# Experts' gate and up products with the weights as the loaded operand: results come out transposed, and the loop covers six tiles

## The chip, the core and the metric

The kernel runs on one core of a Trainium2 chip. The metric is the time of one execution on the device, in microseconds (us); the timed runs give a median, and one further execution was recorded by the profiler. Engines are named as in the profile: PE is TensorE (PEld its weight loads, PEldq the instructions that its sequencer executes itself), DVE is VectorE, ACT ScalarE, POOL GpSimd, SP the engine that issues transfers. A matmul first loads a block of 128 x 128 (the loaded operand) and then streams the columns of the other operand past it.

## What is computed

One block of a transformer: attention with a layer norm, then a mixture of experts with a layer norm. The change lies in the experts. Cut to them, for 2048 tokens of width 256:

```python
top_w, top_i = jax.lax.top_k(probs, 2)          # 8 experts, 2 for each token
for e in range(8):
    gate = x @ ws[e, :512, :].T                 # 256 -> 512
    up = x @ ws[e, 512:, :].T
    h = jax.nn.silu(gate) * up
    out = out + combine[:, e:e + 1] * (h @ w2s[e].T)   # 512 -> 256
```

## The kernel before

The kernel runs attention first, then sorts each token's two choices by expert into 39 tiles (`NTILES`) of 128 rows; a table holds the expert and the first slot of every tile. The expert stage is written once per engine, as an own stream of instructions; semaphores order the streams.

For tile `j`: SP loads the tile's token numbers; POOL gathers the rows (`gather`, three buffers) and, two tiles later, adds results into memory (`add_result`, one after the other, each waits until the one before has landed). PE transposes the rows (`rows_T`, four 128 x 128 blocks: 256 columns in two float16 parts, a high and a low one), ACT copies them out of PSUM (`columns`). PE forms gate and up (`half`): the token block is the loaded operand, 512 weight columns stream by, and the sum runs over two halves of the depth (`KC`) and three products of the parts (high x high, high x low, low x high), 6 matmuls in each half. ACT applies silu, DVE multiplies (`scalar_tensor_tensor`, line 1170) into `HH`, which has tokens on the partitions. PE transposes `HH` (`hidden_T`, four float32 blocks), DVE copies it (line 1174) to `HT`, and PE multiplies it with the second weights (`down`, float32, shown as 8 matmuls of 256 columns). ACT scales the result by the token's weight (`result`).

On PE the order of a tile is gate(j), rows_T(j+1), up(j), down(j-1), hidden_T(j). All experts' weights lie in SBUF. Which expert a tile has is known only at run time: `expert(j)` loads its number into a register, and every weight address is computed from it by a register instruction. The first three tiles stand ahead of a loop, the loop (`Fori`) covers three tiles a pass, and the last three stand behind it; a pass looks up the expert of the tile before it again.

Of the kernel before, what the change touches and what calls it, by code (L numbers as in the profile page):

```python
# [28 lines left out]
ALU = mybir.AluOpType  # L29
ACT = mybir.ActivationFunctionType  # L30
AX = mybir.AxisListType

P = 128
B, T, E = 4, 512, 256
# [4 lines left out]
KC = E // P  # L39
# [8 lines left out]
NX, FF, TOPK = 8, 512, 2  # L48
REGION = NTOK
NTILES = NTOK * TOPK // P + NX - 1  # L50
TRIO = 3
# [6 lines left out]
UNIT = FF  # L58
# [24 lines left out]
def block_kernel(nc, x, xT, w_attn, b_attn, w_proj, b_proj, router_wT, w1T, w2T, cos_sin, cf, cb, kones, tokid, unused, out):  # L83
    ctx = ExitStack()
    with ctx:
        def sb(name, shape, dt=F32):
            return ctx.enter_context(nc.sbuf_tensor(name, shape, dt))

        def sem(name):
            return ctx.enter_context(nc.semaphore(name))  # L90
# [13 lines left out]
        w1h = W1[:, :].bitcast(F16)  # L104
        W2 = sb("W2", [P, 4 * NX * E])
        CF = sb("CF", [P, cf.shape[1]])
        ident = CF[:, 0:P]
# [18 lines left out]
        CW = sb("CW", [P, 1])  # L126
# [7 lines left out]
        PT = [sb(f"PT{n}", [P, 2 * T]) for n in range(NTG)]  # L134
# [42 lines left out]

        XG = [PT[0][:, 256 * n:256 * n + 256].bitcast(F16) for n in range(3)]
        XGT = [PT[1][:, 256 * n:256 * n + 256].bitcast(F16).rearrange("p (r k t) -> p r k t", r=2, k=KC) for n in range(3)]
        SIL, HH = PT[2][:, 0:512], PT[2][:, 512:1024]  # L180
        HT = PT[3][:, 0:512].rearrange("p (k t) -> p k t", k=4)
        YS = [PT[4][:, 256 * n:256 * n + 256] for n in range(3)]
        IDXA = sb("IDXA", [P, NTILES, 2], I32)
        NF = sb("NF", [P, NX])
# [11 lines left out]
        bank = [PS[:, n, :] for n in range(8)]  # L196
# [188 lines left out]
        def after(first, *waits):  # L385

            if not first:
                for eng, which, value in waits:
                    settle(eng, which, value)

        def settle(eng, which, value):

            if not isinstance(value, int):
                value = eng.to_reg(value)
                eng.wait_ge(which, 1)
            eng.wait_ge(which, value)
# [686 lines left out]
            mm(MISC[:, 0:NX], onesb, MRUN[:, :], start=True, stop=True).then_inc(s["cnt"], 1)  # L1083


        f = {n: sem("c_" + n) for n in ("xt", "xgt", "g", "u", "sil", "h", "th", "ht", "yp", "ys")}
        s_idx, s_g = ([sem(f"s_{n}{q}") for q in range(TRIO)] for n in ("idx", "xg"))
        s_acc = sem("s_acc")
        NTRIO = NTILES // TRIO
        G, U, XP, HP, YP = bank[0], bank[1], bank[2], bank[3], bank[4]  # L1090
        XPh = XP.bitcast(F16)

        def nth(j):

            return 16 * (j // TRIO + 1)
# [41 lines left out]
        @block.scalar  # L1137
        def _(act):
            def columns(j):
                act.wait_ge(f["xt"], j + 1)  # L1140
                act.activation(XGT[j % TRIO].rearrange("p r k t -> p (r k t)"), XPh[:, 0:2 * E], ACT.Copy).then_inc(f["xgt"], 1)  # L1141

            def silu(j):
                act.wait_ge(f["g"], j + 1)
                act.activation(SIL, G, ACT.Silu, scale=CW[:, :]).then_inc(f["sil"], 1)

            def result(j):
                act.wait_ge(f["yp"], j + 1)
                act.wait_ge(s_idx[j % TRIO], nth(j))
                if j >= TRIO:  # L1150
                    act.wait_ge(s_acc, (j - TRIO + 1) * 16)
                act.activation(YS[j % TRIO], YP[:, 0:E], ACT.Copy, scale=IDXA[:, j, 1:2].bitcast(F32)).then_inc(f["ys"], 1)  # L1152

            columns(0)
            for j in range(NTILES):
                if j + 1 < NTILES:
                    columns(j + 1)
                silu(j)
                if j:
                    result(j - 1)  # L1160
            result(NTILES - 1)

        @block.vector
        def _(dve):
            for j in range(NTILES):
                dve.wait_ge(f["sil"], j + 1)
                dve.wait_ge(f["u"], j + 1)
                if j:
                    dve.wait_ge(f["th"], j)
                dve.scalar_tensor_tensor(HH, U, CW[:, :], SIL, ALU.mult, ALU.mult).then_inc(f["h"], 1)  # L1170
                dve.wait_ge(f["th"], j + 1)
                if j:
                    dve.wait_ge(f["yp"], j)
                dve.tensor_copy(HT.rearrange("p k t -> p (k t)"), HP).then_inc(f["ht"], 1)  # L1174

        @block.tensor
        def _(pe):
            mm = nc.tensor.matmul

            def expert(j):  # L1180
                return pe.value_load(TAB[0:1, 1, bass.ds(j, 1)], min_val=0, max_val=NX - 1)

            def rows_T(i, q, j):

                pe.wait_ge(s_g[q], i * 16 + 16)
                after(isinstance(j, int) and j == 0, (pe, f["xgt"], j))
                for k in range(2 * KC):
                    last = nc.tensor.transpose(XPh[:, k * P:(k + 1) * P], XG[q][:, k * P:(k + 1) * P], IDH[:, :])  # L1188
                last.then_inc(f["xt"], 1)

            def half(j, q, e, dst, n, done, used):

                after(isinstance(j, int) and j == 0, (pe, used, j))
                for k in range(KC):
                    for x_part, w_part in ((0, 0), (0, 1), (1, 0)):
                        at = (e + k * NX) * (4 * UNIT) + (2 * n + w_part) * UNIT
                        last = mm(dst, XGT[q][:, x_part, k, :], w1h[:, bass.ds(at, UNIT)], start=(k == x_part == w_part == 0), stop=(k == KC - 1 and x_part == 1))  # L1197
                last.then_inc(done, 1)

            def gate(j, q, e):  # L1200
                pe.wait_ge(f["xgt"], j + 1)
                half(j, q, e, G, 0, f["g"], f["sil"])

            def up(j, q, e):
                half(j, q, e, U, 1, f["u"], f["h"])

            def hidden_T(j):
                pe.wait_ge(f["h"], j + 1)
                after(isinstance(j, int) and j == 0, (pe, f["ht"], j))
                for k in range(FF // P):  # L1210
                    last = nc.tensor.transpose(HP[:, k * P:(k + 1) * P], HH[:, k * P:(k + 1) * P], ident)  # L1211
                last.then_inc(f["th"], 1)

            def down(j, e):
                pe.wait_ge(f["ht"], j + 1)
                after(isinstance(j, int) and j == 0, (pe, f["ys"], j))
                for k in range(FF // P):
                    last = mm(YP[:, 0:E], HT[:, k, :], W2[:, bass.ds((e + k * NX) * E, E)], start=(k == 0), stop=(k == FF // P - 1))  # L1218
                last.then_inc(f["yp"], 1)

            def trio(i, last=False):
                e_before = None
                for q in range(TRIO):
                    j = i * TRIO + q
                    e = expert(j)
                    gate(j, q, e)
                    if q < TRIO - 1:
                        rows_T(i, q + 1, j + 1)
                    elif not last:
                        rows_T(i + 1, 0, j + 1)  # L1230
                    up(j, q, e)
                    if q:
                        down(j - 1, e_before)
                    elif not (isinstance(j, int) and j == 0):
                        down(j - 1, expert(j - 1))
                    hidden_T(j)
                    e_before = e

            pe.wait_ge(s["tab"], 1)
            pe.wait_ge(s_w, 16 * (FF // P))  # L1240
            pe.wait_ge(s["lo"], NUNIT)
            pe.wait_ge(s["exp"], NU * NTG)
            pe.wait_ge(s["Sf"], NU * NSG)
            rows_T(0, 0, 0)
            trio(0)
            with pe.Fori(1, NTRIO - 1) as i:
                trio(i)
            trio(NTRIO - 1, last=True)
            down(NTILES - 1, expert(NTILES - 1))


        d = {n: sem("d_" + n) for n in ("stat", "var", "ve", "rs", "nm", "out")}
# [114 lines left out]
```

## Time and profile before

| | |
|---|---|
| median of 3 timed runs | 561.28 us (557.98 to 562.72) |
| the profiled execution's own time | 557.21 us |
| its span in the trace | 555.4 us |
| PE busy | 446.0 us (80%), 2887 matmuls |
| PEld busy | 271.6 us (49%) |
| DVE busy | 296.2 us (53%) |
| ACT busy | 271.6 us (49%) |
| POOL busy | 195.1 us (35%) |

The busy shares are averages over stages that differ: attention up to some 300 us, the expert stage from 325 to about 528 us, and the last normalisation. Register, branch and semaphore instructions are not counted as busy; a query by source line lists them with their first and last start. A matmul's recorded time holds its way through the array, so matmuls overlap; their pace is read from the chain of waits, which counts from start to start.

### The profile page before, as it was taken

The page shows a single profiled execution, that of the slowest core. Times are in us where ns is not written, and L with a number is a line of the kernel's source. Part 1 is how long each engine was busy: PE and PEld are TensorE (multiplying, and loading weights), DVE is VectorE, ACT ScalarE, POOL GpSimd, SP SyncE. Part 2 cuts the span into 40 slices and gives each one's busy share as a digit, 9 for nine tenths or more (in the row PEclk, how much of TensorE's full clock was granted, in tenths as well). Part 3 has the DMA queues.
Part 4 walks back from the last instruction along what each step waited for, and adds up shares of the span by engine and source line. Part 5 has one row for each costly group of instructions (what it writes and reads, how often), then busy time and mean ns, then how long its engine had stood idle before and what let it go on. Part 6 is the DMA issues. An engine that isn't in the chain of part 4 may idle for free.

```text
span 555.4 us, 10305 instructions
## 1 busy us (share of the span) xinstructions
PE 446.0 (80%) x2887; PEld 271.6 (49%) x2888; DVE 296.2 (53%) x957; ACT 271.6 (49%) x384; POOL 195.1 (35%) x301
## 2 busy tenths in 40 slices
PE   4699589999896898978743059999999999999900
PEld 3365125446542554545433026666666666666600
DVE  2575888887785579785687612232223222222333
ACT  0286437785776488877943613323332332333214
POOL 2200021232145222722462433544554554454322
PEclk9899659999998899999985559999999999999965
DMA  8347885574547254803002022323323322332264
GB/s 267 82 154 243 250 324 186 174 206 152 172 136 54 72 194 128 105 0 115 2 0 76 1 49 38 48 51 57 50 46 56 57 43 51 57 51 45 28 160 162
DMA packets 51793, 57.50 MB, mean 104 GB/s; under 512 B 12560, under 2 KB 47376, under 8 KB 50208
## 3 DMA queue, kind: packets, MB, share of 16 engines
q1 hardware_dynamic: 36192, 39.90, 25.7%
q0 software_dynamic: 8544, 10.44, 11.7%
q10 hardware_dynamic: 7024, 6.77, 4.0%
q8 instruction: 14, 0.23, 0.2%
q14 instruction: 19, 0.16, 0.1%
HBM read 39.10 MB, written 18.16 MB: 103 GB/s over the span
## 4 chain that ended last, share of the span: by engine, by line
PE 38%; DVE 5%; DMA 4%; ACT 4%; issue 3%; POOL 1%; ACTq 0%; SPq 0%; POOLq 0%; DVEq 0%
PE PS L1197 19%; PE PS L1218 12%; PE PS L1211 3%; PE PS L1188 2%; ACT PT L597 2%; DMA sum_rows<-PT,IDXA 1%; POOL slot_token L548 1%; DVE W L820 1%; DMA slot_token<-PAIR,SLI 1%; DVE ST L1287 1%; ACT W L639 1%; DMA PT<-x_rows,IDXA 1%; PE PS L947 1%; DMA PT<-sum_rows 1%; PE PS L908 0%
## 5 line engine op out<-in xcount | busy, mean ns | idle before, releaser
L718 DVE CUSTOM_DVE_ANT_0 PS<-PS,CB 128x512 f32<-128x512 f32 (+3 forms) x256 | 120.8, 513 | 37.7 <-PE PS L908 30.4
L1197 PE MATMUL PS<-W,PT 128*128 x468 | 116.3, 386 | 3.2 <-issue 2.4
L597 ACT ACTIVATE PT<-PS 128x1024 f32<-128x1024 f32 x80 | 80.7, 1023 | 45.9 <-PE PS L930 41.2
L1122 POOL DMA_INDIRECT sum_rows<-PT,IDXA x39 | 61.7, 1582 | 96.6 <-ACT PT L1152 93.8
L1170 DVE SCALAR_TENSOR_TENSOR PT<-PS,CW,PT 128x512 f32<-128x512 f32 x39 | 29.3, 751 | 102.4 <-PE PS L1197 102.4
L908 PE MATMUL PS<-K,Q 96*128 96x512 bf16 (+3 forms) x256 | 66.0, 323 | 21.8 <-DVE MX L718 19.4
L1218 PE MATMUL PS<-W,PT 128*128 x312 | 73.8, 380 | 0.9 <-DVE PT L1174 0.9
L1197 PEld LDWEIGHTS PS<-W,PT 128*128 128x128 f16 x468 | 44.5, 98 | 43.3 <-issue 8.1
L1218 PEld LDWEIGHTS PS<-W,PT 128*128 128x128 f32 x312 | 59.3, 190 | 12.6 <-issue 1.1
L929 PE MATMUL PS<-Q,K 108*128 108x512 bf16 (+3 forms) x256 | 59.6, 304 | 0.1
L1141 ACT ACTIVATE PT<-PS 128x512 f16<-128x512 f16 x39 | 23.3, 597 | 73.7 <-PE PS L1188 73.7
L1174 DVE COPY PT<-PS 128x512 f32<-128x512 f32 x39 | 27.0, 691 | 52.3 <-PE PS L1211 52.3
L1152 ACT ACTIVATE PT<-PS,IDXA 128x256 f32<-128x256 f32 x39 | 18.5, 473 | 73.5 <-PE PS L1218 73.5
L521 POOL TENSOR_SCALAR NM<-MX 128x16 f32<-128x16 f32 x16 | 4.3, 271 | 129.2 <-DVE MX L718 129.0
L930 PE MATMUL PS<-CB 128*128 128x128 bf16 x256 | 47.6, 221 | 0.0
L908 PEld LDWEIGHTS PS<-K,Q 96*128 96x128 bf16 x256 | 19.6, 100 | 57.1 <-DVE MX L718 45.5
L548 POOL DMA_INDIRECT slot_token<-PAIR,SLI x32 | 34.3, 1073 | 35.5 <-DVE PAIR L810 23.8
L947 PE MATMUL PS<-PT,VA 128*32 128x256 f32 (+3 forms) x512 | 45.3, 449 | 1.8 <-ACT Q L620 0.9
L1115 POOL DMA_INDIRECT PT<-x_rows,IDXA x39 | 38.1, 977 | 23.2 <-issue 11.0
L620 ACT ACTIVATE Q<-PS 12x2048 bf16<-12x2048 bf16 x16 | 29.9, 1869 | 14.5 <-PE PS L957 14.2
L718 DVE DVE_READ_ACCUMULATOR2_ANT MX<- 128x1 f32 x256 | 36.0, 141 | 0.0
L1188 PE MATMUL PS<-IDH,PT 128*128 128x128 f16 x156 | 15.5, 224 | 22.8 <-DMA PT<-x_rows,IDXA 22.8
(140 smaller groups left out, 619.0 us busy)
## 6 DMA issues: line engine op xcount, KB each, us to landing
W<-w1T SPq DMA_DIRECT2D x8, 1024.0 KB, 5.9
qk_parts<-W SPq DMA_DIRECT2D x16, 384.0 KB, 3.4
K<-qk_parts SPq DMA_DIRECT2D x96, 64.0 KB, 2.4
Q<-qk_parts SPq DMA_DIRECT2D x96, 64.0 KB, 2.4
W<-w2T SPq DMA_DIRECT2D x4, 1024.0 KB, 4.9
W<-xT SPq DMA_DIRECT2D x4, 512.0 KB, 10.1
x_rows<-X1S ACTq DMA_DIRECT2D x4, 512.0 KB, 3.1
sum_rows<-X ACTq DMA_DIRECT2D x4, 512.0 KB, 5.1
```

Source lines behind the costliest of these rows:

```text
L548: pool.indirect_dma_start(tok_dram, bass.IndirectOffsetOnAxis(ap=SLI[:, n, k:k + 1], axis=0), PAIR[:, n, k, :], None).then_inc(s_sc, 16)
L597: act.activation(PT[n][:, :], STb[slot_of(k, n)].rearrange("p a n -> p (a n)"), ACT.Exp).then_inc(s["exp"], 1)
L620: act.activation(Q[g][SK:SKM, :, :], maxb[SK:SKM, 0:T].unsqueeze(1).broadcast_to([PARTS * GH, GH, T]), ACT.Copy).then_inc(s["qm"], 1)
L718: last = dve.tensor_tensor_reduce(src, src, maskS[:, TT * P - w:], 1.0, LOW, ALU.add, ALU.max, MX[p][:, h, i:i + 1])
L908: last = mm(dst[:, at:at + w], Q[p][0:SK, h, i * P:(i + 1) * P], K[p][0:SK, h, 0:w], start=True, stop=True)
L929: mm(dst[:, at:at + T - j * P], K[g][0:SKM, h, j * P:(j + 1) * P], Q[g][0:SKM, h, j * P:T], start=True, stop=False)
L930: last = mm(dst[:, at:at + P], identb, maskT, start=False, stop=True)
L947: last = mm(Ob[32 * h:32 * h + 32, j * P:T], VA[p][:, j, h, :], PT[gr][:, bk * T + at:bk * T + at + T - j * P], start=(j == 0), stop=(j == ...
L1115: pool.indirect_dma_start(XG[q], None, x1_dram, bass.IndirectOffsetOnAxis(ap=IDXA[:, j, 0:1], axis=0)).then_inc(s_g[q], 16)
L1122: pool.indirect_dma_start(acc_dram, bass.IndirectOffsetOnAxis(ap=IDXA[:, j, 0:1], axis=0), YS[j % TRIO], None, compute_op=ALU.add).then_in ...
L1197: last = mm(dst, XGT[q][:, x_part, k, :], w1h[:, bass.ds(at, UNIT)], start=(k == x_part == w_part == 0), stop=(k == KC - 1 and x_part == 1))
L1218: last = mm(YP[:, 0:E], HT[:, k, :], W2[:, bass.ds((e + k * NX) * E, E)], start=(k == 0), stop=(k == FF // P - 1))
```

## The change

Gate and up swap their operands. A block of 128 weight columns is loaded, and the 128 tokens stream past it, so a half has 4 column blocks x 2 halves of the depth x 3 products = 24 matmuls of 128 columns. The result has the hidden index on the partitions and tokens along the columns, which is what `down` loads. So `hidden_T` and the copy to `HT` are gone, DVE's multiplication writes `HT` itself, and `SIL` and `HT` have two buffers each, chosen by the tile's parity. For the parity to be a constant the loop covers six tiles a pass: six tiles ahead of it, five passes, three tiles behind it.

```diff
             def half(j, q, e, dst, n, done, used):
 
                 after(isinstance(j, int) and j == 0, (pe, used, j))
-                for k in range(KC):
-                    for x_part, w_part in ((0, 0), (0, 1), (1, 0)):
-                        at = (e + k * NX) * (4 * UNIT) + (2 * n + w_part) * UNIT
-                        last = mm(dst, XGT[q][:, x_part, k, :], w1h[:, bass.ds(at, UNIT)], start=(k == x_part == w_part == 0), stop=(k == KC - 1 and x_part == 1))
+                for c in range(FF // P):
+                    for k in range(KC):
+                        for w_part, x_part in ((0, 0), (0, 1), (1, 0)):
+                            at = (e + k * NX) * (4 * UNIT) + (2 * n + w_part) * UNIT + c * P
+                            last = mm(dst[:, c * P:(c + 1) * P], w1h[:, bass.ds(at, P)], XGT[q][:, x_part, k, :],
+                                      start=(k == x_part == w_part == 0), stop=(k == KC - 1 and w_part == 1))
                 last.then_inc(done, 1)
...
-                if j:
-                    dve.wait_ge(f["th"], j)
-                dve.scalar_tensor_tensor(HH, U, CW[:, :], SIL, ALU.mult, ALU.mult).then_inc(f["h"], 1)
-                dve.wait_ge(f["th"], j + 1)
-                if j:
-                    dve.wait_ge(f["yp"], j)
-                dve.tensor_copy(HT.rearrange("p k t -> p (k t)"), HP).then_inc(f["ht"], 1)
+                if j >= 2:
+                    dve.wait_ge(f["yp"], j - 1)
+                dve.scalar_tensor_tensor(HT[j % 2], U, CW[:, :], SIL[j % 2], ALU.mult, ALU.mult).then_inc(f["h"], 1)
...
-            def hidden_T(j):
-                pe.wait_ge(f["h"], j + 1)
-                after(isinstance(j, int) and j == 0, (pe, f["ht"], j))
-                for k in range(FF // P):
-                    last = nc.tensor.transpose(HP[:, k * P:(k + 1) * P], HH[:, k * P:(k + 1) * P], ident)
-                last.then_inc(f["th"], 1)
-
-            def down(j, e):
-                pe.wait_ge(f["ht"], j + 1)
+            def down(j, odd, e):
+                pe.wait_ge(f["h"], j + 1)
                 after(isinstance(j, int) and j == 0, (pe, f["ys"], j))
                 for k in range(FF // P):
-                    last = mm(YP[:, 0:E], HT[:, k, :], W2[:, bass.ds((e + k * NX) * E, E)], start=(k == 0), stop=(k == FF // P - 1))
+                    last = mm(YP[:, 0:E], HT[odd][:, k * P:(k + 1) * P], W2[:, bass.ds((e + k * NX) * E, E)], start=(k == 0), stop=(k == FF // P - 1))
                 last.then_inc(f["yp"], 1)
...
-            trio(0)
-            with pe.Fori(1, NTRIO - 1) as i:
-                trio(i)
-            trio(NTRIO - 1, last=True)
-            down(NTILES - 1, expert(NTILES - 1))
+            group(0, first=True)
+            with pe.Fori(1, NTILES // GROUP) as i:
+                group(i)
+            e_before = expert(NTILES - TRIO - 1)
+            for j in range(NTILES - TRIO, NTILES):
+                e = expert(j)
+                gate(j, j % TRIO, e)
+...
```

Before, on PE, inside the loop, from the end of down to the start of the next tile's gate (ISA is a register instruction of the sequencer, a MATMUL stands for its load and its stream, W1 holds the gate and up weights, W2 those of down, PT1 the transposed tokens, PT2 and PT3 the hidden tile):

```order
L1218 ISA
L1218 MATMUL PS<-W2,PT3 128x256
L1211 MATMUL PS<-CF,PT2 128x128 x4
L1181 ISA
L1181 TENSOR_LOAD TAB
L1181 ISA x2
L1201 REGISTER_ALU
L1197 ISA
L1197 MATMUL PS<-W1,PT1 128x512
L1197 ISA
L1197 MATMUL PS<-W1,PT1 128x512 x2
```

The same place of the new kernel:

```order
L1210 ISA
L1210 MATMUL PS<-W2,PT3 128x256
L1178 ISA
L1178 TENSOR_LOAD TAB
L1178 ISA x2
L1200 REGISTER_ALU
L1195 ISA
L1195 MATMUL PS<-PT1,W1 128x128 x2
L1195 ISA
L1195 MATMUL PS<-PT1,W1 128x128
```

The four transposes of the hidden tile are gone; the matmuls behind each register instruction are a quarter as wide, and the pair of rows at the end stands eight times in a half instead of twice.

Before, on PE, from the end of gate over the row transposes (PT0 holds the gathered rows) to the start of up:

```order
L1197 ISA
L1197 MATMUL PS<-W1,PT1 128x512 x2
L1188 MATMUL PS<-IDH,PT0 128x128 x4
L1197 ISA
L1197 MATMUL PS<-W1,PT1 128x512
```

The same place of the new kernel:

```order
L1195 ISA
L1195 MATMUL PS<-PT1,W1 128x128
L1185 MATMUL PS<-IDH,PT0 128x128 x4
L1195 ISA
L1195 MATMUL PS<-PT1,W1 128x128 x2
```

The transposes keep their place; only the products around them changed. On DVE the pair of rows 1170 and 1174, 39 times, becomes 39 rows of the multiplication alone.

## Rows read from the trace of the kernel before

**Rows 1.** Busy time in three stretches: attention loop, start and middle of the expert stage.

```profile
core 0: us, PE busy (x) PEld busy (x) DVE busy (x) ACT busy (x) POOL busy (x), PEclk, DMA share, GB/s
201.50:253.10 51.60, 45.80 (x418) 26.20 (x413) 40.64 (x181) 40.07 (x51) 19.71 (x50) 1.00 0.46 97
325.00:340.00 15.00, 13.80 (x63) 7.34 (x64) 2.88 (x4) 3.58 (x7) 3.54 (x4) 0.81 0.15 26
400.00:420.00 20.00, 19.53 (x110) 13.28 (x108) 5.77 (x8) 6.60 (x12) 9.95 (x9) 1.00 0.33 53
```

**Rows 2.** Chain of waits, one tile and the next loop head: start us, us, what.

```profile
398.69 1.29 PE PS L1197 x6
399.99 0.22 PE PS L1188 x4
400.21 1.29 PE PS L1197 x6
401.51 1.73 PE PS L1218 x8
403.24 0.44 PE PS L1211 x4
403.67 0.23 issue
403.90 1.47 PE PS L1197 x6
```

**Rows 3.** Line 1197, whole trace: duration ns min/median/max, first and last start us.

```profile
L1197 PEld LDWEIGHTS PS<-W,PT x468: 94/98/152, 325.1 to 522.9; 128*128 128x128 f16 x156
...
L1197 PEldq FUSED_REGOPS  x312: 46/46/60, 325.0 to 521.4; - x156
```

**Rows 4.** Sequencer of PE from 403.7 to 405.1: lines 1197, 1185, 396.

```profile
L1197 PEldq FUSED_REGOPS  x8: 46/46/60, 403.8 to 405.0; - x8
...
L1185 PEldq FUSED_REGOPS  x1: 42/42/42, 404.3 to 404.3; - x1
...
L396 PEldq EVENT_SEMAPHORE  x2: 51/51/51, 404.4 to 404.5; - x2
```

**Rows 5.** One tile, 407.7 to 412.6: PE's sequencer, and DVE's multiplication.

```profile
L1181 PEldq FUSED_REGOPS  x2: 51/101/151, 407.8 to 408.2; - x2
...
L396 PEldq EVENT_SEMAPHORE  x5: 51/51/51, 408.6 to 410.7; - x5
...
L1218 PEldq FUSED_REGOPS  x4: 46/53/60, 410.1 to 410.6; - x4
...
L1170 DVE SCALAR_TENSOR_TENSOR PT<-PS,CW,PT x2: 749/750/751, 407.0 to 412.0; 128x512 f32<-128x512 f32 x2
```

**Rows 6.** Branches of the expert loop and the attention loop; one head, 402 to 403.5.

```profile
L1246 PEldq COMPARE_BRANCH  x11: 76/208/226, 356.5 to 509.8; - x11
...
L1064 PEldq COMPARE_BRANCH  x2: 83/157/231, 201.2 to 253.1; - x2
...
L1246 PEldq ALU_OP  x1: 32/32/32, 402.4 to 402.4; - x1
...
L1181 PEldq TENSOR_LOAD <-TAB x1: 300/300/300, 402.9 to 402.9; - x1
```

**Rows 7.** Timeline of PE, first gate: start us, us, instructions [idle before].

```profile
325.06 2.74 PE L1197 MATMUL PS<-W,PT 128*128 x6 [0.77 <-ACT PT L1141]
```

**Rows 8.** Chain of waits, end of the expert stage.

```profile
523.51 1.74 PE PS L1218 x8
...
526.02 3.62 DMA sum_rows<-PT,IDXA
...
530.39 3.70 DMA sum_rows<-PT,IDXA
```

**Rows 9.** Costliest groups of the page, VectorE's copy: busy, mean ns | idle before.

```profile
L1174 DVE COPY PT<-PS 128x512 f32<-128x512 f32 x39 | 27.0, 691 | 52.3 <-PE PS L1211 52.3
```

More of the change, by code:

```diff
@@ L179, in block_kernel @@
         XGT = [PT[1][:, 256 * n:256 * n + 256].bitcast(F16).rearrange("p (r k t) -> p r k t", r=2, k=KC) for n in range(3)]
-        SIL, HH = PT[2][:, 0:512], PT[2][:, 512:1024]
-        HT = PT[3][:, 0:512].rearrange("p (k t) -> p k t", k=4)
+        SIL = [PT[2][:, 512 * n:512 * n + 512] for n in range(2)]
+        HT = [PT[3][:, 512 * n:512 * n + 512] for n in range(2)]
         YS = [PT[4][:, 256 * n:256 * n + 256] for n in range(3)]
@@ L1083, in _ @@
             mm(MISC[:, 0:NX], onesb, MRUN[:, :], start=True, stop=True).then_inc(s["cnt"], 1)
-        f = {n: sem("c_" + n) for n in ("xt", "xgt", "g", "u", "sil", "h", "th", "ht", "yp", "ys")}
+        f = {n: sem("c_" + n) for n in ("xt", "xgt", "g", "u", "sil", "h", "yp", "ys")}
         s_idx, s_g = ([sem(f"s_{n}{q}") for q in range(TRIO)] for n in ("idx", "xg"))
@@ L1089, in block_kernel @@
         NTRIO = NTILES // TRIO
-        G, U, XP, HP, YP = bank[0], bank[1], bank[2], bank[3], bank[4]
+        GROUP = 2 * TRIO
+        G, U, XP, YP = bank[0], bank[1], bank[2], bank[3]
         XPh = XP.bitcast(F16)
@@ L1144, in silu @@
                 act.wait_ge(f["g"], j + 1)
-                act.activation(SIL, G, ACT.Silu, scale=CW[:, :]).then_inc(f["sil"], 1)
+                act.activation(SIL[j % 2], G, ACT.Silu, scale=CW[:, :]).then_inc(f["sil"], 1)
             def result(j):
@@ L1205, in up, with group @@
                 half(j, q, e, U, 1, f["u"], f["h"])
-            def hidden_T(j):
+            def down(j, odd, e):
                 pe.wait_ge(f["h"], j + 1)
-                after(isinstance(j, int) and j == 0, (pe, f["ht"], j))
-                for k in range(FF // P):
-                    last = nc.tensor.transpose(HP[:, k * P:(k + 1) * P], HH[:, k * P:(k + 1) * P], ident)
-                last.then_inc(f["th"], 1)
-            def down(j, e):
-                pe.wait_ge(f["ht"], j + 1)
                 after(isinstance(j, int) and j == 0, (pe, f["ys"], j))
                 for k in range(FF // P):
-                    last = mm(YP[:, 0:E], HT[:, k, :], W2[:, bass.ds((e + k * NX) * E, E)], start=(k == 0), stop=(k == FF // P - 1))
+                    last = mm(YP[:, 0:E], HT[odd][:, k * P:(k + 1) * P], W2[:, bass.ds((e + k * NX) * E, E)], start=(k == 0), stop=(k == FF // P - 1))
                 last.then_inc(f["yp"], 1)
-            def trio(i, last=False):
+            def group(i, first=False, last=False):
                 e_before = None
-                for q in range(TRIO):
-                    j = i * TRIO + q
+                for q in range(GROUP):
+                    j = i * GROUP + q
                     e = expert(j)
[L1226 to L1231, printed above, removed]
+                    gate(j, q % TRIO, e)
+                    if q < GROUP - 1:
+                        rows_T(i * 2 + (q + 1) // TRIO, (q + 1) % TRIO, j + 1)
+                    else:
+                        rows_T(i * 2 + 2, 0, j + 1)
+                    up(j, q % TRIO, e)
                     if q:
[L1233 to L1236, printed above, removed]
+                        down(j - 1, (q - 1) % 2, e_before)
+                    elif not first:
+                        down(j - 1, 1, expert(j - 1))
                     e_before = e
@@ L1244, in _ @@
             rows_T(0, 0, 0)
-            trio(0)
-            with pe.Fori(1, NTRIO - 1) as i:
-                trio(i)
-            trio(NTRIO - 1, last=True)
-            down(NTILES - 1, expert(NTILES - 1))
+            group(0, first=True)
[5 more added lines that the diff above has]
+                gate(j, j % TRIO, e)
+                if j + 1 < NTILES:
+                    rows_T(j // TRIO, (j + 1) % TRIO, j + 1)
+                up(j, j % TRIO, e)
+                down(j - 1, (j - 1) % 2, e_before)
+                e_before = e
+            down(NTILES - 1, (NTILES - 1) % 2, e_before)
         d = {n: sem("d_" + n) for n in ("stat", "var", "ve", "rs", "nm", "out")}
```

## Prediction

> **What bounds the kernel now.** I read the stretches first: from 325 to 528 us, the expert stage, TensorE is busy nearly all the time at full granted clock (19.53 of 20.00 us) while every other engine is idle for half of it or more [rows 1]. The chain of waits shows the period of one tile on TensorE alone: gate 1.29 us, four transposes of the rows 0.22, up 1.29, down 1.73, four transposes of the hidden tile 0.44, together 4.97; once in three tiles TensorE also waits 0.23 "issue" [rows 2]. The stage runs from the first gate at 325.06 [rows 7] to the end of the last but one down at 523.51 + 1.74 = 525.25 [rows 8]: 200.2 us, 5.13 a tile.
>
> That "issue" led me to a second resource: TensorE's own sequencer, which executes the register instructions that compute the address of an expert's weights. They are few now (312, eight a tile [rows 3]), but they are not free. At the head of the loop, where nothing blocks it, the sequencer passes 11 of its own instructions (8 for addresses, 1 and 2 for waits) between 403.8 and 405.0 [rows 4]: 10 gaps in 1.2 us, so 0.12 to 0.125 each, though one instruction runs only 46 ns. Between two of them lie one or two matmuls with their loads, and four pairs lie between the two waits; the gap is the same, so what costs is the register instruction and not the number of matmuls behind it. A whole tile is passed from 407.8 to 410.7, 2.9 us; then the sequencer stands still until the hidden tile is multiplied, at 412.0 + 0.75 [rows 5]. So today it has some 2 us of slack in 5, and the array is the bound.
>
> **The change, part by part.**
>
> *The array.* Gate and up become 24 matmuls of 128 columns each instead of 6 of 512. Four pairs of load and matmul at 128 columns in 16-bit take 0.22 us [rows 2], 0.055 a pair, although one load lasts 98 ns [rows 3]: the loads run beside the matmuls. A half is then 24 x 0.055 = 1.32 (1.29 now). Down stays at 1.73, the row transposes at 0.22, the hidden transposes (0.44) go. Array per tile: 1.32 + 0.22 + 1.32 + 1.73 = 4.59, against 4.97. For loads whose address is in a register the trace has no row (the register now serves the streamed operand). Bounds: no cost, as with the streamed operand, or one more sequencer slot of 0.1 each, 4.8 us a tile. I take none, since the rows nearest to it, matmuls with such an address between two register instructions, add nothing visible.
>
> The Trainium skill's page "TensorE: Matmul & The Clock Gate" (section "Back-to-back issue gap") gives about 81 ns for a sustained pair at 128 columns, where this trace has 55. By the page the array would need an estimated 48 x 0.081 + 0.22 + 1.73 = 5.84 us a tile, so the change would lose on the array alone.
>
> *The sequencer.* Each block of 128 weight columns has its own address. Per half there are 4 column blocks x 2 halves of the depth x 2 parts of the weights = 16 addresses where there were 4; per tile 32 instead of 8. The order of the new kernel shows one register instruction ahead of every one or two matmuls. Added: 24 x 0.125 = 3.0 us. The tile of [rows 5] had no register instruction for the wait on the gather; half of the new tiles have one, 0.1 each, and the ends of the pass are read to 0.1 us; I add 0.07 for both. The waits of the hidden transposes go, but the next tile's first instruction stands where the wait stood. Sum: 2.9 + 3.0 + 0.07 = 5.97 us a tile. That is above 4.59 and above 5.13: the bound passes from the array to the sequencer, and the array's saving is idle time.
>
> *Loop heads.* Looking up the expert of the tile before (407.8 to 408.6, 0.8 us [rows 5]) and branching back (402.4 to 402.9, 0.5 [rows 6]) less one instruction, 1.2 us, were paid every three tiles under the array's cover. They now come every six, with no cover: 5 x 1.2, and 0.8 once ahead of the last three tiles. Nothing speaks for a dear branch over the longer body (6 x 60 matmuls): the attention loop, 410-odd matmuls to the pass [rows 1], branches back in 231 ns, the small loop in 208 [rows 6].
>
> *Waits.* All are met early when the sequencer paces: up of a tile needs the product of the tile before, 0.75 us on VectorE [rows 5], some 4 us after that was released; down needs the result slot of the tile before, free a tile earlier. VectorE's copy of the hidden tile (691 ns a tile [rows 9]) goes and was no bound. On GpSimd the scatters go one after the other, each 3.62 us and about 0.75 to the next start [rows 8], 4.4 a tile: below 5.97, so hidden.
>
> *Start and end.* The first tile runs at half clock, as now (0.81 granted on the mean from 325 to 340 [rows 1]; 6 matmuls in 2.74 us [rows 7]). Its halves of 24 x 0.11 = 2.64 and transposes of 0.43 make 5.7 us, which there exceeds the sequencer. After the last but one down the rest is unchanged: the result, two scatters in a row, the last normalisation [rows 8]; the last down (1.74) still fits under the first of these scatters.
>
> *Sum.* 5.7 + 38 x 5.97 + 5 x 1.2 + 0.8 + (1.73 - 0.5 that the last down lags its issue) = 5.7 + 226.9 + 6.0 + 0.8 + 1.2 = 240.6 us, against 200.2: +40.4. The profiled execution took 557.21, so 597.6; the median of the timed runs is 561.28, 4.1 higher, which would give 601.7. I forecast 600.
>
> Bounds: the gap of the 24 added instructions at 0.10 (the shortest step in [rows 4], 404.3 to 404.4, with no matmul between) or 0.15 (three gaps in 0.5 us, down's in [rows 5]) moves the sum by 24 x 0.025 x 39 = 23 us either way: 577 to 621. The middle is nearest, since gate and up are those of [rows 4].
>
> **The rivals.**
>
> *A. The array stays the bound, and the kernel gets faster.* This needs the sequencer to pass an address instruction faster in a long row of them. A tile without them is 5.97 - 32 x 0.125 = 1.97, heads 0.2; so the sides change at (5.13 - 2.17) / 32 = 0.092 us an instruction. Down to 4.59, the gain is 0.5 x 39 = 20 us: about 541. For it speaks that one instruction runs only 46 ns [rows 3]; against it that even the shortest step is 0.1 [rows 4]. Chance 0.05; landing between 0.090 and 0.095, no change, 0.03.
>
> *B. The loads are not hidden, or are dear because their address is in a register.* Then a pair costs 0.055 + 0.098 and a tile 48 x 0.153 + 1.95 = 9.3, or with a slot of 0.1 per load 5.97 + 4.8 = 10.8: 720 to 780. Against it stand the 0.22 for four pairs [rows 2]. Chance 0.04. The page named above (Part 3, "What overlaps and what doesn't") says that a load overlaps a running matmul only when it goes to other rows of the array. The trace contradicts that here, as full-height loads of 98 ns vanish between matmuls.
>
> *C. The clock falls.* TensorE now streams about 4.6 of 6 us. At 1.2 GHz a tile takes twice the array, 9.2 us; each ten tiles spent so add 32 us. In a pass of the attention loop TensorE is busy 45.80 of 51.60 us, waiting often, and keeps clock 1.00 [rows 1]; and at half clock the array would be busy without a break. Chance 0.05, with 632 for ten tiles.
>
> **How the numbers follow.** Forecast 0.83, A 0.05, no change 0.03, B 0.04, C 0.05. The range is 584 to 630: the forecast's bounds on the median's base (577 + 4 to 621 + 4), its lower end cut because matmuls always stand between the instructions, its upper end stretched towards C. One per cent is about what a measurement of this kernel can tell from no change. Faster by over 1% 0.05, within 1% 0.03, slower 0.92.
>
> **What the changed profile would show.** If right: gate starts 5.9 to 6.0 us apart within a group of six and 7.2 at a loop head; TensorE idle for "issue" between its short matmuls; 32 address instructions a tile, 0.12 to 0.13 apart without a stop; clock still 1.00; pairs 0.055 apart when queued. It is wrong if the address instructions come closer than 0.1 us, if the loads show as gaps while work is queued, or if the clock drops inside the stage.

## Result and profile after

| | kernel before | changed kernel |
|---|---|---|
| median of the timed runs, us | 559.99 (556.32 to 562.72, 10 runs) | 598.83 (596.17 to 602.24, 10 runs) |
| expert stage, first gate to the end of the last but one down, us | 200.2 | 240.1 |
| one tile inside a group / at a loop head, from the start of one down to that of the next, us | 4.98 to 5.07 / 5.33 to 5.42 | 5.79 to 6.26 (mean 5.98) / 7.29 to 7.41 |

The ratio is 1.0699, with a 95% interval of 1.0662 to 1.0735: the changed kernel is slower by 7%, 38.8 us between the medians. The expert stage alone grew by 39.9 us in the profiled executions, so the whole loss lies there. The profiled execution of the changed kernel took 600.03 us; its stage began 2.9 us later than before's (328.00 against 325.06), which the change does not touch. That start moves from run to run: 325.06 to 335.89 us over the eight profiled executions of this study. So stages are compared below, beside the ratios.

The stretches of the changed kernel, to be laid against [rows 1]; columns as there:

```profile
325.00:340.00 15.00, 12.58 (x128) 11.54 (x129) 1.50 (x2) 3.39 (x6) 3.70 (x4) 0.70 0.22 47
400.00:420.00 20.00, 19.10 (x184) 15.45 (x183) 2.25 (x3) 4.95 (x9) 7.69 (x6) 1.00 0.25 40
400.00:480.00 80.00, 78.04 (x776) 63.63 (x774) 9.04 (x13) 21.43 (x39) 33.31 (x26) 1.00 0.26 42
```

TensorE reads as busy for 19.10 of 20 us at granted clock 1.00, where before it was 19.53. From the busy share alone nothing is wrong. The chain of waits shows the pace (one tile, answering [rows 2]):

```profile
408.24 1.69 PE PS L1195 x24
409.94 0.28 PE PS L1185 x4
410.22 1.97 PE PS L1195 x24
412.19 0.00 issue
412.20 1.99 PE PS L1210 x8
414.19 1.70 PE PS L1195 x24
```

Line 1195 is gate and up, 1185 the transposes of the rows, 1210 down. A gate and an up of 24 matmuls take 1.69 and 1.97 us, where 24 pairs at 0.055 would take 1.32; the tile is 5.95 long. The same line over the whole trace, with what waited for it, and then one stretch of its gate at a loop head, answering [rows 3] and [rows 4] (duration ns min/median/max, first and last start us):

```profile
L1195 PEld LDWEIGHTS PS<-PT,W x1872: 94/97/152, 328.0 to 565.9; 128*128 x188
L1195 PE MATMUL PS<-PT,W x1872: 218/226/315, 328.0 to 565.9; 128*128 128x128 f16 x188
L1195 PEldq FUSED_REGOPS  x1248: 46/46/60, 327.9 to 565.8; - x179
...
  DVE PT L1171: 219.0, 39
```

```profile
L1195 PE MATMUL PS<-PT,W x22: 218/227/228, 400.9 to 402.7; 128*128 128x128 f16 x22
L1195 PEld LDWEIGHTS PS<-PT,W x20: 94/96/99, 401.1 to 402.6; 128*128 x20
L1195 PEldq FUSED_REGOPS  x13: 46/46/46, 401.1 to 402.6; - x13
```

FUSED_REGOPS are the register instructions. 1248 of them are 32 for each of 39 tiles, where [rows 3] has 312. In the stretch 13 of them start between 401.1 and 402.6: 12 gaps in 1.5 us, 0.125 each, while each record is 46 ns long. Sixteen gaps make 2.0 us, and that is the length of a half.

The first gate and the end of the stage, answering [rows 7] and [rows 8]:

```profile
328.00 2.74 PE L1195 MATMUL PS<-PT,W 128*128 128x128 f16 x24 [0.77 <-ACT PT L1142]
```

```profile
566.10 2.00 PE PS L1210 x8
568.11 0.02 issue
568.13 0.48 ACT PT L1153
568.61 0.27 issue
568.88 3.67 DMA sum_rows<-PT,IDXA
...
573.30 3.61 DMA sum_rows<-PT,IDXA
```

The first gate at reduced clock is as long as before, 2.74 us. From the end of the last but one down (568.10) to its scatter there are 0.78 us, before 0.77; the tail did not change.

### The profile page after: what moved, and what is told of

It is laid out like the page before. It is cut to its first block, busy times and chain, and to the rows that moved or that the text cites. A ratio compares the mean times of both kernels' runs of the same rounds, so it can differ in the third digit from the quotient of the medians.

```text
span 598.2 us, 13561 instructions
## 1 busy us (share of the span) xinstructions
PE 486.6 (81%) x4135; PEld 334.7 (56%) x4136; DVE 269.4 (45%) x918; ACT 271.8 (45%) x384; POOL 195.2 (33%) x301
## 4 chain that ended last, share of the span: by engine, by line
PE 61%; DVE 14%; DMA 7%; issue 7%; ACT 5%; SPq 3%; POOL 1%; DVEq 0%; ACTq 0%; POOLq 0%
PE PS L1195 25%; PE PS L1210 13%; PE PS L908 5%; PE PS L947 5%; DVE PS L718 5%; PE PS L929 2%; PE PS L379 2%; PE PS L1185 2%; PE PS L982 2%; SPq L463 2%; DMA Q<-qk_parts 2%; DMA W<-w_attn 2%; ACT PT L597 1%; DVE MX L718 1%; DMA sum_rows<-PT,IDXA 1%
## 5 line engine op out<-in xcount | busy, mean ns | idle before, releaser
L1195 PE MATMUL PS<-PT,W 128*128 128x128 f16 x1872 | 158.0, 226 | 1.1 <-ACT PT L1142 0.8
L1195 PEld LDWEIGHTS PS<-PT,W 128*128 x1872 | 129.9, 98 | 29.6 <-issue 3.6
L1171 DVE SCALAR_TENSOR_TENSOR PT<-PS,CW,PT 128x512 f32<-128x512 f32 x39 | 29.3, 751 | 219.0 <-PE PS L1195 219.0
L1210 PE MATMUL PS<-W,PT 128*128 x312 | 77.6, 392 | 5.6 <-DVE PT L1171 4.4
L1210 PEld LDWEIGHTS PS<-W,PT 128*128 128x128 f32 x312 | 56.1, 190 | 16.9 <-issue 7.3
L929 PEld LDWEIGHTS PS<-Q,K 108*128 108x128 bf16 x256 | 25.5, 100 | 14.9 <-ACT PT L597 2.1
```

The costliest lines, as they stand in the source:

```text
L929: mm(dst[:, at:at + T - j * P], K[g][0:SKM, h, j * P:(j + 1) * P], Q[g][0:SKM, h, j * P:T], start=True, stop=False)
L1195: last = mm(dst[:, c * P:(c + 1) * P], w1h[:, bass.ds(at, P)], XGT[q][:, x_part, k, :], start=(k == x_part == w_part == 0), stop=(k == KC ...
L1210: last = mm(YP[:, 0:E], HT[odd][:, k * P:(k + 1) * P], W2[:, bass.ds((e + k * NX) * E, E)], start=(k == 0), stop=(k == FF // P - 1))
```

## Experiments

Theory S is the prediction's: what sets the tile is the larger of array and sequencer, and the sequencer passes a register instruction each 0.125 us whatever lies between two of them. Rival L: the 128x128 loads are what costs, by themselves or because their address is in a register. Stages of the runs below go from the first gate to the start of the last matmul of the last but one down plus 0.215, the spacing of down's matmuls; read so, they are 200.0 for before and 239.9 for the changed kernel. Tiles are counted from the start of one down to that of the next.

### Four addresses to a register instruction

The changed kernel with the same loads and matmuls in the same order. Only the addresses differ: they are worked out ahead of each column block, on a view of the weights in bytes, and one register instruction then yields four of them, 8 a tile instead of 32. (In the cut, `d` is the column block `c`; down keeps its four.)

```diff
+        w1b = W1[:, :].bitcast(mybir.dt.uint8)
...
+                def block(c, k, w):
+                    return w1b[:, 2 * (k * NX * 4 * UNIT + (2 * n + w) * UNIT + c * P):][:, bass.ds(e * (8 * UNIT), 2 * P)].bitcast(F16)
...
+                            for k in range(KC):
+                                for w in range(2):
+                                    pe.lower_ap(block(d, k, w), for_matmul_weights=True)
...
-                            at = (e + k * NX) * (4 * UNIT) + (2 * n + w_part) * UNIT + c * P
-                            last = mm(dst[:, c * P:(c + 1) * P], w1h[:, bass.ds(at, P)], XGT[q][:, x_part, k, :],
+                            last = mm(dst[:, c * P:(c + 1) * P], block(c, k, w_part), XGT[q][:, x_part, k, :],
```

> The changed kernel with the same matmuls, the same 32 weight addresses a tile and the same results; only four addresses are worked out by one register instruction, ahead of the six matmuls that use them, so that a tile has 8 register instructions for gate and up instead of 32. Theory S (the sequencer's passing of register instructions, 0.125 us each, is the bound): 24 x 0.125 = 3.0 us of 5.97 go, the sequencer needs about 3 us a tile, the array with 4.59 is the bound, and the stage ends some 20 us earlier than before the change: 536 to 546 us. Rival L (matmuls of 128 columns whose load has its address in a register cost their time themselves): no change against the changed kernel, 595 to 602 us.

Measured: 548.51 us (547.56 to 549.79), ratio 0.9747 to the kernel before (0.9676 to 0.9819); before's median on that chip was 562.32. That is 50 us below the changed kernel and below the kernel before too, by 1.8 to 3.2%. The chain of waits of one tile, the busy time of a stretch, line 1203 (gate and up here; 1218 is down, 1186 the rows), and line 1200, the register instructions of gate and up:

```profile
397.38 1.78 PE PS L1218 x8
399.16 1.34 PE PS L1203 x24
400.50 0.22 PE PS L1186 x4
400.72 1.34 PE PS L1203 x24
402.06 1.78 PE PS L1218 x8
```

```profile
400.00:480.00 80.00, 80.00 (x1023) 74.68 (x1021) 12.77 (x17) 28.06 (x51) 43.62 (x35) 1.00 0.35 56
```

```profile
L1203 PEld LDWEIGHTS PS<-PT,W x1872: 95/98/151, 332.2 to 514.4; 128*128 x188
L1203 PE MATMUL PS<-PT,W x1872: 219/219/314, 332.2 to 514.4; 128*128 128x128 f16 x188
...
L1200 PEldq FUSED_REGOPS  x312: 55/55/79, 332.1 to 513.2; - x156
```

A half is 1.34 us, 0.056 a pair, and the tile 4.69; the stage is 184.1 us against 239.9. The 1872 loads still take their address from a register and still last 98 ns, and they cost nothing beside the matmuls. Rival L falls. The 312 register instructions are 8 a tile, and from 404.59 to 405.26 they start 0.335 apart, the time of the six pairs of a block: here the sequencer follows the array. The total lies 2.5 us above the range of S: the stage is 4 us longer than the some 180 that the expectation implies (20 less than 200; the tile is 4.69 instead of 4.59, and the last experiment comes back to it).

### Two addresses to a register instruction

The same with the offset in elements instead of bytes; one instruction then yields two addresses, 16 a tile.

```diff
-                    return w1b[:, 2 * (k * NX * 4 * UNIT + (2 * n + w) * UNIT + c * P):][:, bass.ds(e * (8 * UNIT), 2 * P)].bitcast(F16)
+                    return w1h[:, bass.ds((e + k * NX) * (4 * UNIT) + (2 * n + w) * UNIT + c * P, P)]
```

> The same with two addresses in one register instruction, 16 instead of 32 a tile, each somewhat longer (six additions and multiplications in one). Theory S: 16 x 0.14 + 1.97 = 4.2 us a tile on the sequencer, still below the array's 4.59, so 537 to 549 us, within 4 us of the kernel with 8. Rival L: 595 to 602 us.

Measured: 549.86 us (548.39 to 550.02), ratio 0.9766 (0.9696 to 0.9836), 0.9 us above the range of S. Tiles inside a group are 4.69 as with four; the tiles next to a loop head are 4.73 to 5.65 instead of 4.73 to 4.83, and the stage 186.35, 2.3 longer. So the number of register instructions does not matter in proportion: going from 32 to 16 a tile takes 53.6 us off the stage, from 16 to 8 another 2.3, and that at the heads. This is what S says of two resources, of which the longer one counts. How much of the 2.3 us comes from the instructions stays open, since in this run single loads of an expert's number took up to 612 ns (median 317).

This kernel also separates the register instruction from the change between it and a matmul. Two of them stand one behind the other with no matmul between, and start 0.132 us apart (median of 312); over the six pairs to the next block it is 0.153 (from 403.6 to 404.2). So the time goes with the register instruction, not with the matmuls behind it.

### The kernel before, with its stream cut in pieces

The old orientation (tokens loaded, weights streaming), the stream of 512 columns cut in four of 128 or in two of 256, each with its own address: 32 or 16 register instructions a tile for gate and up. The order of the three products changes too. The array's work is as before apart from the added loads, and their addresses are fixed.

```diff
-                for k in range(KC):
-                    for x_part, w_part in ((0, 0), (0, 1), (1, 0)):
-                        at = (e + k * NX) * (4 * UNIT) + (2 * n + w_part) * UNIT
-                        last = mm(dst, XGT[q][:, x_part, k, :], w1h[:, bass.ds(at, UNIT)], start=(k == x_part == w_part == 0), stop=(k == KC - 1 and x_part == 1))
+                W = P
+                for c in range(FF // W):
+                    for k in range(KC):
+                        for x_part, w_part in ((0, 0), (1, 0), (0, 1)):
+                            at = (e + k * NX) * (4 * UNIT) + (2 * n + w_part) * UNIT + c * W
+                            last = mm(dst[:, c * W:(c + 1) * W], XGT[q][:, x_part, k, :], w1h[:, bass.ds(at, W)],
+                                      start=(k == x_part == w_part == 0), stop=(k == KC - 1 and w_part == 1))
```

With pieces of 128:

> The kernel before, operands as before (tokens loaded, weights streaming, hidden tile transposed), only each stream of 512 columns cut into four of 128 with an address each: 24 matmuls and 16 register instructions a half. Theory S: the sequencer needs 5.97 us a tile as in the changed kernel, about 0.2 more for standing still at the hidden tile, and 1.2 at each of 12 loop heads: 39 x 6.15 + 14 = 254 us for the stage against 200: 603 to 620 us, slower than the changed kernel. Rival L (the swap of operands costs): the array's work is that of before plus 0.06 us a tile, 556 to 566 us.

Measured: 624.30 us (623.82 to 625.52), ratio 1.1104 (1.1025 to 1.1184). Tiles are 6.07 to 6.16, 6.52 to 6.66 and, at each head, 7.68 to 7.80; the stage 263.35 (254 expected, the total 4 us above the range). The slow pace comes without any turned operand: it goes with the addresses. In the tile ahead of a head, the 6.52, the sequencer's wait for the hidden tile lasts 0.45 us (401.80 to 402.25); behind a head, where the tile is 6.07, it lasts 0.16 (416.05 to 416.20).

With pieces of 256 (W = 2 * P):

> The kernel before with each stream cut into two of 256 columns: 12 matmuls and 8 register instructions a half, twice those of before. Theory S: the sequencer needs 2.9 + 8 x 0.125 = 3.9 us a tile, less than the array's 5.0, so twice the instructions cost next to nothing inside a pass, and about 0.5 us more at each of 12 loop heads: 558 to 570 us. A theory by which each register instruction costs its time wherever it stands: 8 x 0.125 x 39 = 39 us more, about 599 us. Rival L: 556 to 563 us.

Measured: 573.54 us (568.62 to 578.17), ratio 1.0166 (1.0077 to 1.0255), 3.5 us above the range of S and 25 below the theory of a price for each. The profiled execution is the longest of the four, so only its tiles are used, which stand beside [rows 2]; the granted clock from 400 to 480 us is 1.00. Inside a group they are 5.01 to 5.11, where before had 4.98: 8 more register instructions and 12 more pairs a tile cost 0.03 to 0.13 us, not the 8 x 0.125 = 1.0 us that a price for each would give. At a head the tile is 5.98 to 6.16 instead of 5.33 to 5.42, 0.6 to 0.7 more (0.5 expected); twelve heads at 0.15 more than expected are 1.8 of the 3.5 us. The chain there, and the sequencer in the same place:

```profile
404.13 1.31 PE PS L1199 x12
405.44 0.45 issue
405.90 1.99 PE PS L1221 x8
```

```profile
L1181 PEldq FUSED_REGOPS  x2: 46/98/151, 404.7 to 405.3; - x2
L1181 PEldq TENSOR_LOAD <-TAB x1: 418/418/418, 404.8 to 404.8; - x1
L1181 PEldq SEQ_ASSERT  x1: 18/18/18, 405.5 to 405.5; - x1
```

Gate and up still run at full pace (1.31), but down starts 0.45 late, because the sequencer looks up the expert of the tile before (404.7 to 405.7) just ahead of it. With 16 register instructions a tile the sequencer has no lead left at a head, and the lookup shows.

### The kernel before, with four addresses to an instruction

The matmuls of the kernel before, 2 instead of 8 register instructions a tile for gate and up.

```diff
+                def block(k, w):
+                    return w1b[:, 2 * (k * NX * 4 * UNIT + (2 * n + w) * UNIT):][:, bass.ds(e * (8 * UNIT), 2 * UNIT)].bitcast(F16)
+
+                for k in range(KC):
+                    for w in range(2):
+                        pe.lower_ap(block(k, w))
...
-                        at = (e + k * NX) * (4 * UNIT) + (2 * n + w_part) * UNIT
-                        last = mm(dst, XGT[q][:, x_part, k, :], w1h[:, bass.ds(at, UNIT)], start=(k == x_part == w_part == 0), stop=(k == KC - 1 and x_part == 1))
+                        last = mm(dst, XGT[q][:, x_part, k, :], block(k, w_part), start=(k == x_part == w_part == 0), stop=(k == KC - 1 and x_part == 1))
```

> The kernel before, with the addresses of gate and up worked out four to a register instruction: 2 such instructions a tile instead of 8 for gate and up, 6 in all instead of 12 with down's; the matmuls, their order and the results are those of the kernel before. Theory S (what counts is the larger of sequencer and array; the array sets the pace of before's tiles, 12 x 0.125 = 1.5 us of register instructions lie under 4.98 us of streams): inner tiles stay at 4.98 us, heads at 5.3 to 5.4 or 0.1 lower, so a gain of 0 to 3 us, 556 to 563 us. Rival, every register instruction costs its time wherever it stands: 39 tiles x 6 x 0.125 us = 29 us less, about 531 us, with inner tiles of 4.2 us.

Measured: 563.77 us (557.36 to 566.97, 10 runs), ratio 1.0020 (0.9975 to 1.0064) to before's 561.88: the same, 0.8 us above the range of S and 33 us above the rival. The chain of a tile and the next head, to be laid against [rows 2] (1203 gate and up, 1189 rows, 1224 down, 1217 hidden tile):

```profile
390.31 1.32 PE PS L1203 x6
391.63 0.22 PE PS L1189 x4
391.86 1.29 PE PS L1203 x6
393.15 1.73 PE PS L1224 x8
394.88 0.44 PE PS L1217 x4
395.31 0.20 issue
395.52 1.47 PE PS L1203 x6
```

Tile and head are before's to 0.03 us. Where the array is the bound, fewer register instructions buy nothing. So the gain of the first experiment comes from both edits together: the turned operand shortens the array's tile, and the batched addresses let it.

### Down's addresses batched too

The first experiment's kernel, with the four addresses of down in one instruction as well (9 a tile for gate, up and down instead of 12).

```diff
+                def rows2(k):
+                    return w2b[:, 4 * k * NX * E:][:, bass.ds(e * (4 * E), 4 * E)].bitcast(F32)
+
+                for k in range(FF // P):
+                    pe.lower_ap(rows2(k))
...
-                    last = mm(YP[:, 0:E], HT[odd][:, k * P:(k + 1) * P], W2[:, bass.ds((e + k * NX) * E, E)], start=(k == 0), stop=(k == FF // P - 1))
+                    last = mm(YP[:, 0:E], HT[odd][:, k * P:(k + 1) * P], rows2(k), start=(k == 0), stop=(k == FF // P - 1))
```

> The changed kernel with four addresses to a register instruction for gate and up (as in e1_four_per_instr), and now for down as well: one register instruction a tile there instead of four, 9 in all instead of 12. Theory S: at a tile of 4.69 us the array is what sets the pace, and 12 x 0.125 = 1.5 us of register instructions lie under it, so inner tiles stay at 4.69 us (down 1.78 us as in e1), heads at 4.7 to 4.8; 546 to 550 us, within 1.5 us of e1. Rival, every register instruction costs its time: 39 x 3 x 0.13 = 15 us less, about 533 us. A third: the 0.05 us by which down's first matmuls run over comes from its address instruction, then tiles of 4.59 to 4.64 us and 2 to 4 us less.

Measured: 545.78 us (544.37 to 546.70), ratio 0.9709 (0.9654 to 0.9764). That is 0.2 us below the range of S and 2.7 below the first experiment, where 1.5 was expected. But the two ran on different chips, their intervals against before overlap, and the stage is the same, 184.3 against 184.1; nothing of 15 us. The chain of one tile (1204 gate and up, 1187 rows, 1224 down), and the eight matmuls of that down:

```profile
397.97 1.34 PE PS L1204 x24
399.31 1.78 PE PS L1224 x8
401.09 1.34 PE PS L1204 x24
402.43 0.22 PE PS L1187 x4
```

```profile
L1224 PEld LDWEIGHTS PS<-W,PT x8: 190/190/192, 399.1 to 400.5; 128*128 128x128 f32 x8
L1224 PE MATMUL PS<-W,PT x8: 379/379/435, 399.1 to 400.7; 128*128 x8
```

Down is still 1.78, and the tile 4.69, so the 0.05 us over the 1.73 of before does not come from its address instructions, and the third reading in the expectation falls, although the total would fit it. The rows point to its first load: the first of the eight matmuls is 435 ns long, the others 379, a difference of 56. That load lasts 190 ns and stands behind matmuls of 128 columns that follow each other every 56 ns; before, it stood behind matmuls of 512 columns. In the kernel of the 256 pieces, where the matmuls ahead follow each other every 109 ns, the first of the eight lasts 382 ns. That the pace ahead of it is the cause is read from these rows and was not tried by itself.

## Why the prediction was right, and where not

**The sequencer as the bound: right.** 5.97 us a tile were predicted; the 31 spacings from down to down of the changed kernel away from the six heads have a mean of 5.98. Its own sign was the starts of gate: they are 5.79 to 6.42 apart, and 5.52 for the first, at reduced clock, where it said 5.9 to 6.0; into the five heads they are 7.24 to 7.29, where it said 7.2. The sequencer's records of one such tile (406.15 to 412.09 us) fill it without a stop, each counted to the start of the next: 32 addresses for gate and up 4.09, down's four 0.56, the lookup of the expert 0.84 with the wait's arithmetic, four waits 0.44; together 5.94. The cause is shown from three sides: the same matmuls with a quarter of the register instructions take 4.69, before's orientation with 32 of them takes 6.07 or more, and taking register instructions away where the array is the bound changes nothing (1.0020). The bounds had two slips that the result does not test: 577 as the lower one adds to the rounded 600, where the sum gives 597.6 - 23.4 = 574; and three gaps in 0.5 us are 0.167 each, not 0.15.

**Free loads: right, and it had to be tested.** By the 81 ns a pair of the Trainium skill's page "TensorE: Matmul & The Clock Gate" (section "Back-to-back issue gap"), the array alone would have needed an estimated 5.84 us a tile, so the time of the changed kernel does not tell that reason from the sequencer. The first experiment does: 0.056 us a pair over 1872 pairs, each with a load of its own. Rival B is out. The Trainium skill's page "TensorE: Matmul & The Clock Gate" (Part 3, "What overlaps and what doesn't") says that a load overlaps a matmul in flight only in a different row group; for these full-height loads the 0.056 us contradicts it. Rival A did not happen, since the gap stayed at 0.125; nor C, the granted clock being 1.00 from 400 to 480 us.

**The array at 4.59: too low by 0.10.** Free of the sequencer it is 4.69: 0.02 more for each half (1.34, 0.056 a pair instead of 0.055) and 0.05 more for down, the rest being rounding. Under the sequencer's 5.97 this did not touch the forecast, but rival A's gain was too high by 0.1 x 39 = 4 us.

**Loop heads at 1.2 us: too low.** The five heads are 7.34 on the mean, 1.36 above 5.98. At one of them the branch and the second lookup stand as follows, answering [rows 5] and [rows 6]:

```profile
L1237 PEldq ALU_OP  x1: 32/32/32, 399.3 to 399.3; - x1
L1237 PEldq COMPARE_BRANCH  x1: 216/216/216, 399.4 to 399.4; - x1
...
L1178 PEldq FUSED_REGOPS  x2: 46/98/151, 405.2 to 405.7; - x2
L1178 PEldq TENSOR_LOAD <-TAB x1: 305/305/305, 405.3 to 405.3; - x1
```

The second lookup holds the sequencer from 405.20 to the next wait at 406.05, 0.85 us instead of the 0.8 I read from [rows 5]; branching back, from 399.27 to 399.77 less the instruction that it replaces, is 0.39 for the 0.4 taken. That makes 1.24. The rest of the 1.36 is that a head always has the register instruction of line 1182 (0.10, which two of the five other tiles of a pass have) and some gaps that are longer by 0.02 to 0.1. Five times 0.16 is 0.8 us. The last head came out at 0.57 for 0.8, and the first four spacings at 5.79 to 5.91 for 5.97: ahead of the loop and behind it, where a tile's number is fixed, the lookup's records lack one register instruction and the wait's arithmetic, 0.20 us together. The stage came out at 240.1 against 240.6, and this closeness is partly luck: from the first down's start to the last but one's it is 228.6 us, 0.9 more than the terms give, and the two ends together are 1.4 less.

**"TensorE idle for issue between its short matmuls": wrong.** The page of the changed kernel has

```profile
PE 486.6 (81%) x4135; PEld 334.7 (56%) x4136; DVE 269.4 (45%) x918; ACT 271.8 (45%) x384; POOL 195.2 (33%) x301
L1195 PE MATMUL PS<-PT,W 128*128 128x128 f16 x1872 | 158.0, 226 | 1.1 <-ACT PT L1142 0.8
```

Line 1195 has 1.1 us of idle time in the whole stage. A matmul's record lasts 226 ns, so it covers gaps of 0.125 us whether the array is fed or not. The starving shows in two other places: in the pace (24 matmuls in 2.0 us where 1.34 is possible) and in the loads' busy time, 63.63 of 80 us here against 74.68 in the first experiment. The head of the Trainium skill's page "Perfetto Trace Analysis" says that busy time of matmuls is a bad measure because they are pipelined, and names the loads' busy share among what to use instead; these traces agree, with 63.63 against 74.68.

**Waits met early: right.** VectorE's multiplication sat idle 219.0 us for line 1195 (the row above): it waited for TensorE, not the other way round. In the chain 0.76 us at one head is put down to it (405.50); but the product that down needs there had started at 398.9, and the sequencer's rows above show that the lookup stood there.

## What to carry to other kernels

Before cutting work into more and smaller instructions, count the register instructions that their addresses need on that engine's sequencer, price them at the gap between their starts (here 0.125 us, not the 46 ns of a record), add its waits, lookups and branches, and take the larger of this sum and the array's time for each stage. If the sequencer comes out longer, several addresses in one instruction can save the idea: the change as made lost 7%, and with 9 register instructions a tile for gate, up and down instead of 36 it won 2.9% (0.9654 to 0.9764). TensorE read as busy at its full clock here and was still starved; compare its pace with what the same instructions do when queued.

## What the runs showed of the hardware

- A register instruction of TensorE's sequencer occupies it for 0.124 us (the median of 1171 gaps in the expert stage; 0.128 on the mean of the tile above) though its record is 46 ns long, with one or two pairs between. One that yields two addresses has a record of 74 ns and occupies it for 0.132 with no matmul behind it (second experiment); one that yields four has a record of 55 ns (x312 in the first experiment) and did not slow the array. The Trainium skill's page "Perfetto Trace Analysis" (section "Sequencer-only Instruction (DRAIN, etc)") states that a record holds the execution alone and that fetch, decode and the wait lie outside it, which fits the 78 ns between two records.
- Loads of 128x128 in 16-bit, 98 ns each with an address from a register, pass behind matmuls of 128 columns every 56 ns (24 pairs in 1.34 us in the first experiment). A 32-bit load of 190 ns behind them shows by about 0.05 us, as read from the rows of the last experiment.
- The lookup of an expert from the table costs the sequencer 0.85 us in all, of which the load itself is 305 ns (the median over the stage is 302); the one shown from the kernel of the 256 pieces took 418, and one in the second experiment 612.
